# GpSimd's layer norm in two parts, and the first mask of two chunks in three given to TensorE

### What does this kernel compute?

```python
feats   = einsum('bnf,hfo->bhno', h, kernel)
f_self  = einsum('bnf,hfd->hbnd', h, attention_kernel)
f_other = einsum('bnf,hfd->hbdn', h, attention_kernel_2)
scores  = einsum('hbnd,hbdm->hbnm', f_self, f_other)
masked  = a * scores
masked  = where(masked >= 0, masked, 0.2 * masked) / sqrt(16)
masked  = masked + where(a == 0, -1e9, 0)
attn    = softmax(masked, axis=-1) * where(a == 0, 0, 1)
node    = relu(einsum('bhnm,bhmo->bhno', attn, feats) + bias)
y       = x + concat_heads(node)
out     = (y - mean(y)) / sqrt(var(y) + 1e-5)      # over the 64 features
```

### What was edited?

GpSimd's `norm` is split in two. `spread` (wait for the statistics, variance, power) is called at step 21; `norm`, with the four normalised tiles, stays at step 23. Step 0 leaves `POOL_STEPS` for second and third chunks, except for the last chunk, which had no such steps; at these steps TensorE adds the mask with two matmuls.

```diff
-    POOL_STEPS = ((0, 2, 4, 6, 8, 12, 14, 18, 20, 22), (0, 2, 4, 6, 8, 10, 12, 15, 18, 20, 22), (0, 2, 4, 6, 8, 10, 12, 15, 20, 22))
+    POOL_STEPS = ((0, 2, 4, 6, 8, 12, 14, 18, 20, 22), (2, 4, 6, 8, 10, 12, 15, 18, 20, 22), (2, 4, 6, 8, 10, 12, 15, 20, 22))
...
-            RESIDUAL_AT, NORM_AT, SHIFT_AT, SPLIT_AT = 13, 23, 17, 11
+            RESIDUAL_AT, NORM_AT, SHIFT_AT, SPLIT_AT, SPREAD_AT = 13, 23, 17, 11, 21
...
-            def norm(k):
+            def spread(k):
                 gp.wait_ge(stats_ready, k + 1)
                 gp.tensor_scalar(var_eps[:, :], moments[:, :, 1], EPS, 1.0, ALU.add, ALU.mult).then_inc(rstd_step, 1)
                 gp.wait_ge(rstd_step, 2 * k + 1)
                 gp.tensor_tensor(rstd[:, :], var_eps[:, :], minus_half[:, :], ALU.pow).then_inc(rstd_step, 1)
+
+            def norm(k):
                 gp.wait_ge(rstd_step, 2 * k + 2)
...
+                    if u == SPREAD_AT and k > 0:
+                        spread(k - 1)
                     if u == NORM_AT and k > 0:
                         norm(k - 1)
```

### Where does the old version spend its time?

The page is one execution under the profiler, slowest core; times in us unless marked ns, Lnnn a source line. Parts: engine busy times, 40 slices in busy tenths (PEclk is TensorE's granted clock), DMA queues, the critical chain, the costliest instruction groups (busy, mean ns, idle before and its releaser), DMA issues. The chain is left out here.

```text
span 1094.6 us, 17210 instructions
## 1 busy us (share of the span) xinstructions
PE 1030.1 (94%) x5731; PEld 347.0 (32%) x5794; DVE 860.5 (79%) x1951; ACT 1023.3 (93%) x859; POOL 860.4 (79%) x712
## 2 busy tenths in 40 slices
PE   6899999999999999999999999999999999999985
PEld 3222333333333333333333333333333333333221
DVE  5987778787788787887788877878778877787895
ACT  1189999999999999999999999999999999999996
POOL 6565887987878878889779888798787887886762
PEclk9899999999999999999999999999999999999998
DMA  7992752737545466536636375273764545630300
GB/s 182 229 282 50 211 127 60 187 69 202 148 77 156 97 168 158 133 99 126 174 115 175 67 197 144 60 187 70 201 148 78 156 89 161 156 74 8 63 16 10
DMA packets 216745, 139.83 MB, mean 128 GB/s; under 512 B 197360, under 2 KB 198512, under 8 KB 216656
## 3 DMA queue, kind: packets, MB, share of 16 engines
q1 hardware_dynamic: 214176, 137.54, 51.2%
q10 hardware_dynamic: 2480, 1.19, 0.6%
HBM read 78.28 MB, written 3.07 MB: 74 GB/s over the span
## 5 line engine op out<-in xcount | busy, mean ns | idle before, releaser
L474 POOL TENSOR_TENSOR exps<-exps,mask_t 128x1024 f32<-128x1024 f32 (+3 forms) x238 | 499.3, 2102 | 156.1 <-ACT exps L637 150.3
L637 ACT ACTIVATE exps<-scores 128x1024 f32<-128x1024 f32 (+1 forms) x561 | 546.8, 1040 | 30.2 <-PE scores L1038 22.9
L594 ACT ACTIVATE exps<-exps 128x2048 f32<-128x2048 f32 (+3 forms) x288 | 549.9, 1910 | 4.4 <-POOL exps L474 3.3
L670 DVE CUSTOM_DVE_ANT_0 masked_out<-turn,mask 128x1024 bf16<-128x1024 f32 (+1 forms) x368 | 450.0, 1223 | 119.9 <-PE turn L918 110.4
L1035 PE MATMUL scores<-q_stack,k_stack 108*128 108x512 bf16 (+4 forms) x1152 | 389.8, 375 | 9.3 <-ACT exps L637 2.8
L918 PE MATMUL turn<-k_stack,q_stack 96*128 96x512 bf16 (+1 forms) x1128 | 356.6, 379 | 20.7 <-DVE halves L670 12.6
L948 PE MATMUL attended<-exps,values 128*32 128x512 f32 (+3 forms) x2304 | 304.7, 594 | 1.7 <-ACT exps L594 1.7
L679 DVE CUSTOM_DVE_ANT_0 masked_out<-turn,mask 128x476 bf16<-128x476 f32 (+1 forms) x368 | 239.3, 650 | 33.4 <-PE turn L918 28.0
L1030 PE MATMUL scores<-mask_t,eye_b 128*128 128x512 bf16 (+3 forms) x583 | 218.6, 375 | 6.3 <-ACT exps L637 5.3
L918 PEld LDWEIGHTS turn<-k_stack,q_stack 96*128 96x128 bf16 (+1 forms) x1128 | 96.0, 99 | 295.3 <-DVE halves L670 106.5
L1035 PEld LDWEIGHTS scores<-q_stack,k_stack 108*128 108x128 bf16 (+2 forms) x1152 | 106.0, 100 | 163.6 <-ACT exps L637 69.7
(11 more groups left out here) (99 smaller groups left out, 407.9 us busy)
## 6 DMA issues: line engine op xcount, KB each, us to landing
adj_in<-in_adj_dram SPq DMA_DIRECT2D x88, 750.0 KB, 5.5
q_stack<-part SPq DMA_DIRECT2D x192, 46.9 KB, 2.1
k_stack<-part SPq DMA_DIRECT2D x170, 46.9 KB, 2.1
adj_in<-in_adj_dram SPq DMA_DIRECT2D x8, 468.8 KB
x_in<-in_x_dram SPq DMA_DIRECT2D x8, 352.0 KB
residual<-in_x_dram SPq DMA_DIRECT2D x16, 128.0 KB
out_dram<-normed SPq DMA_DIRECT2D x16, 128.0 KB
mask_t<-mask SPq DMA_TRANSPOSE x96, 4.2
```

The source lines that it names most:

```text
L474: gp.tensor_tensor(exps[m, g % EXPS, :, 0:n], exps[m, g % EXPS, :, 0:n], mask_t[m, k % 2, mt, 0:n].rearrange("m (a n) -> m a n", a=1).to_b ...
L594: act.activation(both, both, ACT.Exp, scale=SCALE).then_inc(probs_ready, 1)
L637: act.activation(exps[m, g % EXPS, :, 0:width(k)], scores[m, g % 2, :, 0:width(k)], ACT.Prelu, alpha=SLOPE).then_inc(leaky_by_act, 1)
L670: ve.tensor_tensor_reduce(out=masked_out[n, 0, 0:2 * CHUNK], in0=wide[n, :, :].rearrange("n b m -> n (b m)"), in1=mask[n, k % 2, t, 0:2 * ...
```

### How fast was the old version?

| What | Value |
|---|---|
| median of three runs | 1097.0 us (1095.87 to 1097.83) |
| the profiled execution, and its span | 1096.33 us, 1094.6 us |
| busy: TensorE, ScalarE | 94%, 93% |
| busy: VectorE, GpSimd | 79%, 79% |
| mean granted clock of TensorE | 0.993 |
| GpSimd mask addition (L474) | 238 times, 2134 ns median |
| GpSimd variance (L529), power (L531), four norms (L536) | 0.20, 1.04, 2.28 us |
| ScalarE idle at exps, ended by GpSimd masks | 3.3 us, 15 times |
| ScalarE idle at leaky steps from 60 us on, ended by TensorE (L1035) | 6.5 us, 21 times |
| TensorE weight loads of scores (L1035, L1030) held by ScalarE, 60 to 1060 us | 69.5 and 40.0 us |
| ScalarE, from the start of a leaky pair to that of the exp behind it, steady | 1.81 us in first and second chunks, 1.69 us in third |
| the same at one entry to a first chunk | 1.96 us (580.30 to 582.26) |

### Faster or slower?

New time over old: 0.998, so close to no change.

The changed kernel takes 1094.27 us (median of 20 runs, 1093.64 to 1100.0) against 1096.35 us for the kernel before (median of 20, 1095.33 to 1102.41). The ratio is 0.998, with a 95% interval of 0.997 to 0.9989: faster by 0.19%, some 2.1 us, less than half of the 4.5 us that the sum of the prediction gave. The time lies inside the range of the prediction (1090.5 to 1096.5 us), and the gain lies at the border between "faster by over 0.2%", which had the chance 0.72, and "within 0.2%", which had 0.21.

What follows compares the result with a forecast made beforehand. ScalarE was taken to bound the kernel; removing its boundary waits for GpSimd gave 5.7 us at most, about 4.5 us after a fifth off for late waits on TensorE. Forecast 1092.5 us, range 1090.5 to 1096.5.

Steps and rivals of the forecast that it cites:

- the sum of the prediction: Chunk entries: 7 x 0.41 + 8 x 0.22 + 7 x 0.15 = 5.7 us at most, about 4.5 us after a fifth off.
- 0.22 and 0.41 us: Entries to second and third chunks: ScalarE's exp loses this much each time to GpSimd's late mask; the change removes it.
- the delay fits, and TensorE catches up: Chunk starts: two more mask matmuls, 0.41 to 0.43 us in each of 15 chunks, fit because scores are ready early.
- The 110 us: Over the span, TensorE was said to wait for ScalarE some 110 us, so it could catch up.
- The prediction's own opposite case: Chunk starts: no TensorE slack, late scores and maxima; 6.5 us less some 3 gives about 1100.5 us; slower by over 0.2%: 0.07.
- the idle time before step 22's mask: On GpSimd, variance and power (about 1.3 us) fit into the idle 1.43 us there, VectorE's statistics being done.
- the 0.15 us: Entries to first chunks: spacing 1.96 against 1.81 was GpSimd's lateness, to be removed, counted as 7 x 0.15.
- The fifth taken off for late places: Late in the chunk, where ScalarE waits for TensorE (6.5 us in all): a fifth off the gain, leaving about 4.5 us.

### Why was the prediction right in its direction and too high in its gain?

**What held.** The prediction said that ScalarE bounds the kernel, that at the entries to second and third chunks its exp stood behind a late mask of GpSimd, by 0.22 and 0.41 us, and that the change would take these waits away. The trace agrees: 1.61 us over the second chunks and 2.89 over the third, 4.5 us together where 8 x 0.22 + 7 x 0.41 gave 4.6. This is the main cause of the kernel being faster. Seven second chunks gained and not eight, since no norm runs ahead of the first of them. ScalarE's waits for GpSimd at its exps went from 3.3 us to 0.3.

**It takes only one of the two edits.** With the split alone the entries gained 2.90 and 1.62 us, with the masks alone 2.88 and 1.61, with both 2.89 and 1.61. Both edits remove the same wait, and together they pay the prices of both: 1.35 us near the end for the split, and in second chunks 1.44 us, where the masks alone paid 0.76 and the split alone nothing. The kernel with the split alone took 0.9977 of the time before, with the masks alone 0.9965, with both 0.998. The intervals of these ratios overlap, so their order is not settled by the times; what each edit costs is read from the traces.

**The step that failed first: "the delay fits, and TensorE catches up".** The prediction held that two more mask matmuls, 0.43 us, would not delay ScalarE, as the scores right at the entry to a third chunk were ready 1.5 us before they were read and as TensorE waits some 110 us for ScalarE. At the entries it is true. But in a second chunk TensorE hardly waits for ScalarE (in the kernel before, the profile lists no idle time of its matmuls from 490 to 533 us that ScalarE ended), so it carries the 0.43 us along, until the 24 small matmuls for the next graph's values (1.55 us) stand between two steps. In the changed kernel the scores of the step behind them were issued at 508.14, behind ScalarE's start on the pair at 507.89; before, they were issued at 509.31 for a pair that started at 509.57. ScalarE loses 0.21 us per second chunk, 1.44 in all, nearly the whole gain at their entries. With the mask of second chunks put back on GpSimd this became -0.09. The 110 us were misread: they are idle times of the weight loads (69.5 and 40.0 us), which overlap the matmuls. Of the matmuls for scores and masks the page of the kernel before puts only 2.8 and 5.3 us of idle time down to ScalarE, over the whole span. So there was little slack to catch up in. The prediction's own opposite case, that filling products leave TensorE no slack and ScalarE waits for late scores, was thus the true mechanism in a third of the chunks, at half of its price.

**The term that was not in the sum: VectorE's step in the last chunk but one.** The prediction took the idle time before step 22's mask for free. In this chunk VectorE does some leaky steps, and GpSimd has 0.92 us of idle time there instead of 1.4. Variance and power put the mask's start next to VectorE's second leaky instruction, which then took 3.26 us instead of 1.91, and the kernel lost 1.35 us. With only this chunk's norm put back in one piece, the instruction took 1.91 us and the last two chunks lost 0.13 us instead of 1.49; the kernel then took 1092.9 us, 0.9956 of the time before, and is the fastest of those measured. The Trainium skill ("SBUF — State Buffer", section "Who interferes with whom", and the page's summary of rules) states that a VectorE instruction with two inputs in SBUF contends with a GpSimd instruction that reads SBUF, and that the second one to issue blocks until the first finishes. The trace agrees: the instruction, begun 0.02 us after GpSimd's mask, ended 1.15 us after the mask's end.

**A term that was given the wrong owner.** For first chunks the prediction read a spacing of 1.96 us against 1.81 at the entry and took the 0.15 us for GpSimd's. The profile named no releaser there. In the changed kernel GpSimd's first mask ended 3.3 us sooner at such an entry and ScalarE itself came 1.8 us sooner, and the spacing stayed 1.96 at six of the seven entries of this kind; the seventh is the one where a wait of 0.24 us for GpSimd did stand in the trace (0.38 us gained). So 1.05 us of the sum became 0.39. The trace of the kernel before could have told: where GpSimd's mask released the exp of an entry, the exp started 0.11 us after the mask's end, at all seven third chunks, at the seven second chunks that gained (where no bracket stands either) and at the seventh first chunk; at the other six it started 0.22 us after it. There the pair itself was late: TensorE's scores for its second instruction ended at 581.30, and that instruction started at 581.34, 1.04 us after the first, where 0.90 is usual. A spacing tells that something is late; the distance to the supposed supplier tells whether it was that one.

**A gain that was not foreseen.** The prediction put ScalarE's waits for GpSimd, 3.3 us in all, mostly at the chunk boundaries. In the trace of the kernel before, 8 of the 15 stand there, 1.5 us, and 6 stand at step 14 of first chunks, another 1.5 us. In first chunks GpSimd runs without a pause from the norm to step 14's mask, and the exp there waited 0.24 us for it. With the split GpSimd has a pause of 0.87 us before the second mask of the chunk, step 14's mask starts at 604.00 us instead of 606.41, and the wait goes: 6 x 0.35, 2.10 us, of which 1.31 are lost again one tile later, where the leaky pair starts later after its exp than the steady spacing (2.02 us, 606.51 to 608.53, against 1.80). TensorE's scores just ahead of that pair came 1.79 us sooner than before, no more than ScalarE had gained up to step 14; that they are what the pair waits for fits, but was not tested. With the masks alone neither the gain nor the loss was there.

**The sum as it came out:** -2.89 - 1.61 (entries) + 1.44 (second chunks) + 0.50 (third chunks) - 0.39 - 2.10 + 1.31 (first chunks) + 1.49 (the end) - 0.22 (start) = -2.5 us, beside 2.4 in the spans of the two profiled executions. The fifth taken off for late places, 1.1 us, stood for give-backs of 1.44, 0.50, 1.31 and 1.49, which are 4.7 us; the unforeseen 2.10 us made up for part of that. That the time still fell inside the range owes something to this and to a range 6 us wide.

### What carries over to other kernels?

When one engine bounds the kernel and others feed it by turns, list its steady spacings and look for the places that depart from them; then ask of each edit which of these places it touches, and what stands next in line there: a removed wait is worth only the distance to the second-latest supplier, which a later filler can set many steps on. If two edits free the same wait, try each alone before taking both. A weight load that waits is no idle matmul: take an engine's slack from the rows of its matmuls. And look at the chunks that are scheduled differently from the rest: a move that is free in 22 chunks can collide in the one where another engine's work is laid out otherwise.

### What did the runs show of the hardware?

A GpSimd mask (2.13 us) and a VectorE instruction with two SBUF operands (1.2 us alone) do not share time: VectorE's took from 1.91 to 3.28 us, by how much of GpSimd's instruction was still to run, and ended 1.1 to 1.2 us after it. VectorE's instruction just ahead, which takes one operand from the scores in PSUM, took 1.21 us while the mask ran (1047.80 in the kernel before), as it did elsewhere. It goes the other way too: GpSimd's variance over 128x4 elements, 0.20 us elsewhere, took 1.06 us beside VectorE's step (1043.11 in the changed kernel), and ended 0.06 us after it.

TensorE's granted clock can fall in one execution and not in another with the same lead-up: in a stretch of 1.60 us with 0.16 us of work it fell, and was 0.50 (1.2 GHz) for over 2.4 us behind it, in one kernel; with 0.12 us of work in the same stretch it stayed at 1.00 (2.4 GHz) in another. No run here shows what tells the two apart. With gains of 2 us at stake, this alone makes single executions a poor judge, and the place where a shift arises a better one.
